# A transformer layer on one core: a buffer for a's scaled copy, an earlier release of a bank, and four pieces of work at other places

### What is the reference?

```python
z   = softmax(mask(q @ k.T / 8)) @ v                # 16 heads, q, k, v from x
x   = layernorm(x + einsum('bqhc,chd->bqd', z, W_out) + b_out)
h   = layernorm(x) * gamma + beta
w1  = (fc1_q - 128) * fc1_scales                     # 256 x 1024
w2  = (fc2_q - 128) * fc2_scales                     # 1024 x 256
out = layernorm(x + 0.5 * (silu(h @ w1 + b1) @ w2 + b2))
```

### What does the change do?

The scaled copy of a goes to a buffer of its own, `a_scaled`, so that it follows the high copy without a wait; `fc1` waits for the SiLU of the chunk two before, no longer for its copies; the constants are worked out at the head of VectorE's feed-forward program; the projection of block 2 stands behind block 0; and the last norm's root of block 6 is taken in block 7, after its chunk 1.

```diff
+        a_scaled = w_lo_all[:, 3 * D:3 * D + 2 * QB].rearrange("p (d t) -> p d t", d=2)
...
+        FIRST_PROJECTED = 0
...
                 if c0 == FFN_PEAK:
-                    w1_p, w2_p, gam_p, bet_p, b1_p = [powers[:, c0 + k:c0 + k + 1] for k in range(5)]
-                    h_bits, a_bits = h_bound[:, 0:1].bitcast(I32), a_bound[:, 0:1].bitcast(I32)
-                    step(nc.vector.tensor_scalar(h_bound[:, 1:2], bet_p, 2.0, None, ALU.mult))
...
-                    step(nc.vector.tensor_scalar(bet_s[:, :], bet[:, :], h_scale[:, :], None, ALU.mult))
                     dve.sem_inc(scaled, 1)
                     dve.sem_inc(ring_read, 1)
                     return
...
+        def projects(i):
+            return FIRST_PROJECTED <= i < TOKB - 2
...
                     pool.wait_ge(act_ready, i * FT + f + 1 + START)
-                    nc.gpsimd.tensor_tensor(a_lo[:, f, :], a_full[:, f % 2, :], a_hi[:, f, :],
-                                            ALU.subtract).then_inc(a_split, 1)
+                    nc.gpsimd.tensor_tensor(a_lo[:, f, :], a_scaled[:, f % 2, :], a_hi[:, f, :], ALU.subtract).then_inc(a_split, 1)
...
                 if i != 1:
-                    pe.wait_ge(wo_read, (1 if i == 2 else i) + START)
+                    pe.wait_ge(wo_read, i + START)
...
             def fc1(i, f):
-                pe.wait_ge(act_ready, i * FT + max(0, f - 1) + START)
+                pe.wait_ge(silu_done, i * FT + max(0, f - 1) + START)
...
-                if more == 2 and i:
+                if projects(i):
                     out_projection(i + 2)
...
             out_projection(1)
             turn(0)
-            out_projection(2)
...
-                    act.wait_ge(silu_done, at)
-                    nc.scalar.activation(a_hi[:, f, :], a_full[:, f % 2, :], ACT.Copy, scale=a_scale[:, :]).then_inc(a_high, 1)
-                    act.wait_ge(a_high, at)
-                    nc.scalar.activation(a_full[:, f % 2, :], a_full[:, f % 2, :], ACT.Copy,
-                                         scale=a_scale[:, :]).then_inc(act_ready, 1)
+                    act.wait_ge(silu_done, at + START)
+                    for dst in (a_hi[:, f, :], a_scaled[:, f % 2, :]):
+                        last = nc.scalar.activation(dst, a_full[:, f % 2, :], ACT.Copy, scale=a_scale[:, :])
+                    last.then_inc(act_ready, 1)
+                    if f == 1 and i and not projects(i - 1):
+                        root(3 * i + 1)
                     if more and f in ROOTS_AT:
                         root(3 * i + 2 + ROOTS_AT.index(f))
-                root(3 * i + 4 if more else 3 * i + 2)
-                if more:
+                if not more:
+                    root(3 * i + 2)
+                elif projects(i):
+                    root(3 * i + 4)
                     preload_silu(i + 1)
...
+            def constants():
+                step = Chain(ffn_consts, 0).done
...
             dve.wait_ge(b2_halved, 1)
+            constants()
             to_norms(0, 0, 0)
```

More of the change, by code:

```diff
@@ L401, in program @@
         preloaded = sem("preloaded")
-        silu_done, a_high = sem("silu_done"), sem("a_high")
+        silu_done, ffn_consts = sem("silu_done"), sem("ffn_consts")
         stored = [sem("stored0"), sem("stored1")]
@@ L1214, in feed_forward_scalar @@
             act.sem_inc(act_ready, START)
+            act.sem_inc(silu_done, START)
             act.sem_inc(preloaded, START)
@@ L1230, in step @@
                                          scale=u_inverse[:, :]).then_inc(silu_done, 1)
-                    act.wait_ge(silu_done, at)
-                    nc.scalar.activation(a_hi[:, f, :], a_full[:, f % 2, :], ACT.Copy, scale=a_scale[:, :]).then_inc(a_high, 1)
-                    act.wait_ge(a_high, at)
-                    nc.scalar.activation(a_full[:, f % 2, :], a_full[:, f % 2, :], ACT.Copy,
-                                         scale=a_scale[:, :]).then_inc(act_ready, 1)
+                    act.wait_ge(silu_done, at + START)
[4 more added lines that the diff above has]
+                        root(3 * i + 1)
                     if more and f in ROOTS_AT:
                         root(3 * i + 2 + ROOTS_AT.index(f))
-                root(3 * i + 4 if more else 3 * i + 2)
-                if more:
+                if not more:
+                    root(3 * i + 2)
+                elif projects(i):
+                    root(3 * i + 4)
                     preload_silu(i + 1)
             def preload_silu(n):
-                act.wait_ge(preloaded, n + START)
+                act.wait_ge(preloaded, sum(projects(i) for i in range(n - 1)) + (n > 0) + START)
                 nc.scalar.activation(preload[:, :], b1_s[:, 0:1], ACT.Silu).then_inc(preloaded, 1)
@@ L1283, in normalise @@
                 return last
+            def constants():
+                step = Chain(ffn_consts, 0).done
+                w1_p, w2_p, gam_p, bet_p, b1_p = [power[:, FFN_PEAK + k:FFN_PEAK + k + 1].bitcast(F32) for k in range(5)]
+                h_bits, a_bits = h_bound[:, 0:1].bitcast(I32), a_bound[:, 0:1].bitcast(I32)
+                step(nc.vector.tensor_scalar(h_bound[:, 1:2], bet_p, 2.0, None, ALU.mult))
+                step(nc.vector.scalar_tensor_tensor(out=h_bound[:, 0:1], in0=gam_p, scalar=32.0, in1=h_bound[:, 1:2],
+                                                    op0=ALU.mult, op1=ALU.add))
+                nc.vector.tensor_scalar(h_power[:, 0:1], h_bits, EXPONENT, None, ALU.bitwise_and)
+                step(nc.vector.tensor_scalar(h_power[:, 1:2], h_bits, EXPONENT, EXPONENT, ALU.bitwise_and, ALU.bitwise_xor))
+                h_p = h_power[:, 0:1].bitcast(F32)
+                nc.vector.tensor_scalar(h_scale[:, :], h_power[:, 1:2].bitcast(F32), 2.0 ** 12, None, ALU.mult)
+                nc.vector.tensor_scalar(u_inverse[:, :], w1_p, h_p, 2.0 ** -14, ALU.mult, ALU.mult)
+                step(nc.vector.tensor_scalar(a_bound[:, 1:2], b1_p, 2.0, None, ALU.mult))
+                step(nc.vector.scalar_tensor_tensor(out=a_bound[:, 0:1], in0=u_inverse[:, :], scalar=2.0 ** 24, in1=a_bound[:, 1:2],
+                                                    op0=ALU.mult, op1=ALU.add))
+                nc.vector.tensor_scalar(a_power[:, 0:1], a_bits, EXPONENT, None, ALU.bitwise_and)
+                step(nc.vector.tensor_scalar(a_power[:, 1:2], a_bits, EXPONENT, EXPONENT, ALU.bitwise_and, ALU.bitwise_xor))
+                nc.vector.tensor_scalar(a_scale[:, :], a_power[:, 1:2].bitcast(F32), 2.0 ** 12, None, ALU.mult)
+                nc.vector.tensor_scalar(o_inverse[:, :], w2_p, a_power[:, 0:1].bitcast(F32), 2.0 ** -15, ALU.mult, ALU.mult)
+                nc.vector.tensor_scalar(gam_s[:, :], gam[:, :], h_scale[:, :], None, ALU.mult)
+                step(nc.vector.tensor_scalar(bet_s[:, :], bet[:, :], h_scale[:, :], None, ALU.mult))
             NORMS, LAST = 9, 3
```

### What does the profiler show before the change?

How to read it: one execution, slowest core, us unless ns; L and a number is a source line. 1 busy time by engine, 2 the same in 40 slices (tenths; PEclk the granted TensorE clock), 3 DMA queues, 4 the chain that set the end, 5 groups by cost and what they waited for, 6 DMA issues and landing times.

```text
span 1811.4 us, 53985 instructions
## 1 busy us (share of the span) xinstructions
PE 1697.7 (94%) x21839; PEld 1153.9 (64%) x21839; DVE 1377.2 (76%) x3200; ACT 1567.0 (87%) x3244; POOL 1359.9 (75%) x833
## 2 busy tenths in 40 slices
PE   4799999999999999999999999989999989788886
PEld 2466666666666666666666666656666666565664
DVE  7979798978787879797989797979697825644443
ACT  3599999999999999999989999979999965657775
POOL 3498989898989898888889898979998971222222
PEclk9999999999999999999999999999999999999998
DMA  4013111111111112151212121201121511132200
GB/s 134 13 23 98 25 48 26 49 25 48 26 48 25 49 25 54 21 169 25 49 24 50 25 52 22 52 20 50 24 50 25 170 37 59 70 117 94 71 12 24
DMA packets 113207, 91.82 MB, mean 51 GB/s; under 512 B 73152, under 2 KB 100032, under 8 KB 111808
## 3 DMA queue, kind: packets, MB, share of 16 engines
q1 hardware_dynamic: 112960, 88.38, 18.0%
HBM read 33.82 MB, written 20.97 MB: 30 GB/s over the span
## 4 chain that ended last, share of the span: by engine, by line
PE 66%; ACT 19%; POOL 5%; DVE 5%; issue 4%; DMA 1%; SPq 0%; DVEq 0%; ACTq 0%
PE psum L1027 10%; PE psum L997 10%; PE psum L1031 10%; PE psum L968 7%; PE psum L1142 7%; PE psum L1055 5%; PE psum L1053 5%; PE psum L1057 5%; ACT p_parts L680 5%; ACT p_full L681 4%; PE psum L982 4%; POOL p_parts L576 4%; ACT kb L1229 2%; ACT p_full L1232 2%; PE psum L1033 1%
## 5 line engine op out<-in xcount | busy, mean ns | idle before, releaser
L576 POOL TENSOR_TENSOR p_parts<-p_full,p_parts 128x1024 f16<-128x1024 f32 (+1 forms) x640 | 1161.2, 1841 | 204.2 <-ACT p_full L681 202.3
L680 ACT ACTIVATE p_parts<-psum 128x512 f16<-128x512 f32 (+3 forms) x1280 | 727.3, 568 | 68.5 <-PE psum L1031 41.7
L681 ACT ACTIVATE p_full<-psum 128x512 f32<-128x512 f32 (+3 forms) x1280 | 734.9, 576 | 0.0
L747 DVE TENSOR_REDUCE row_max<-psum 128x1 f32<-128x512 f32 x768 | 484.6, 682 | 16.0 <-PE psum L997 12.9
L1053 PE MATMUL psum<-v,p_parts 128*128 128x65 f16 x4352 | 487.4, 193 | 7.6 <-POOL p_parts L576 4.7
L1055 PE MATMUL psum<-v,p_parts 128*128 128x64 f16 x4352 | 488.9, 194 | 0.0
L1057 PE MATMUL psum<-v,p_parts 128*128 128x65 f16 x4352 | 486.4, 193 | 0.0
L1053 PEld LDWEIGHTS psum<-v,p_parts 128*128 128x128 f16 x4352 | 406.7, 97 | 84.0 <-POOL p_parts L576 12.3
L1027 PE MATMUL psum<-qa,ka 128*128 128x512 f16 (+3 forms) x1280 | 445.3, 349 | 3.7 <-ACT p_full L681 3.4
L1055 PEld LDWEIGHTS psum<-v,p_parts 128*128 128x128 f16 x4352 | 402.8, 97 | 69.9 <-issue 0.6
L1031 PE MATMUL psum<-qb,kb 128*128 128x512 f16 (+3 forms) x1280 | 444.7, 348 | 2.3 <-DVE qb L760 2.2
(11 more groups left out here) (143 smaller groups left out, 2504.2 us busy)
## 6 DMA issues: line engine op xcount, KB each, us to landing
zT_dram<-z_T SPq DMA_DIRECT2D x16, 1024.0 KB, 4.5
qb<-qa SPq DMA_DIRECT2D x128, 64.0 KB, 2.0
ka<-ka SPq DMA_DIRECT2D x128, 64.0 KB, 1.9
shared_z<-zT_dram SPq DMA_DIRECT2D x4, 2048.0 KB, 8.4
x_hi<-zT_dram SPq DMA_DIRECT2D x4, 2048.0 KB, 8.8
shared_z<-xT_dram SPq DMA_DIRECT2D x8, 512.0 KB, 6.7
x_lo<-x_dram SPq DMA_DIRECT2D x8, 512.0 KB, 9.6
out_dram<-qa SPq DMA_DIRECT2D x8, 512.0 KB, 3.3
```

What stands on the lines that cost most here:

```text
L576: nc.gpsimd.tensor_tensor(p_lo[:, at % NP, cols], p_full[:, at % NP, cols], p_hi[:, at % NP, cols], ALU.subtract).then_inc(probs_split, 1)
L680: nc.scalar.activation(p_hi[:, at % NP, to], lane_bank(a)[:, P * f:QB], ACT.Exp, scale=1.0 / SCORE)
L681: nc.scalar.activation(p_full[:, at % NP, to], lane_bank(a)[:, P * f:QB], ACT.Exp, scale=1.0 / SCORE).then_inc(lane_read, 1)
L747: nc.vector.reduce_max(most, bank, AX.X).then_inc(ring_read, 1)
```

### How long did it take before?

| | before |
|---|---|
| time, median of 3 runs | 1814.26 us (1811.79 to 1815.73) |
| profiled execution, own time | 1813.47 us |
| profiled execution, span | 1811.4 us |
| busy: TensorE, ScalarE, VectorE, GpSimd | 94%, 87%, 76%, 75% of the span |
| chain that ended last, by engine | PE 66%, ACT 19%, POOL 5%, DVE 5%, issue 4% |

### What was predicted before the run?

ScalarE was taken to bound each feed-forward block while it makes a, TensorE between blocks. The terms summed as 7.5 + 1 + 4.5 + 2.5 = 15.5 us won, so 1798.8 us, range 1794.5 to 1804.5.

### What happened to the run time?

Change in run time: -1.5%.

The changed kernel takes 1786.3 us (median of 4 runs, 1782.53 to 1789.2) against 1814.17 us before (4 runs): a ratio of 0.9846, with a 95% interval from 0.9824 to 0.9868. The profiled execution took 1787.09 us; its span is 1785.2 us, 26.2 less than before.

The account below looks back on a forecast made before the run.

Parts of the forecast that it names:

- second copy without a wait, by itself: In each of 64 feed-forward chunks ScalarE's second copy starts 0.14 us sooner: 9.0 us, of which 7.5 were counted.
- constants out of attention: In attention TensorE waited 3.2 us for the constants; at the new place VectorE idles: 2.5 us won.
- third projection behind block 0: Ahead of the first block 6.2 us come back; behind it 10.64 us, less a wait and slow matmuls: 1 us won.
- block 6's last root, taken in block 7: In the last block the SiLU begins near 1775.3 instead of 1779.07 and TensorE's slow stretch goes: 4.5 us won.
- the bank's earlier release: In the feed-forward blocks, said to bring little alone while ScalarE sets the pace; no size given.

### Why was the prediction right in direction and wrong in size?

The main cause of the outcome is one wait taken off ScalarE, between the two scaled copies of each chunk of a. With the second copy held behind the first again, and everything else of the change kept, the kernel took 1804.18 us, 17.9 more than the changed one; by the profiled spans 16.9 of the 26.2 us hang on it. The forecast had 7.5 us for it, since it put what the shorter chunks do at a block's end at nothing. The second largest is the place of the constants: with them back inside attention the kernel took 1794.16 us, 7.9 more, where 2.5 were forecast.

Term by term, with the difference of the profiled spans split by the run that has the whole change but the wait between the copies put back (from before to it 9.3 us, from it to the changed kernel 16.9, of which 0.5 lies in attention, where the two do the same):

| term | forecast, us won | measured, us won |
|---|---|---|
| second copy without a wait, by itself | 7.5 | about 9 |
| GpSimd ahead of VectorE at a block's end | not seen | about 7.3 |
| constants out of attention | 2.5 | 6.4 to 7.6 |
| third projection behind block 0 | 1 | -0.9 to -2.5 |
| block 6's last root, taken in block 7 | 4.5 | 3.1 |

The root was not run alone: its term is read from two stages of the traces. Nor was the bank's earlier release; with the copies waiting, a block in the middle takes 39.02 us as it did before, so there it brings nothing by itself, as forecast.

- **The copies.** The mechanism was right: 0.14 us a chunk. The forecast took 7.5 instead of 9.0 on the ground that the last block leans on TensorE. In the kernel before it does: from the second on, its SiLUs stand 2.56 to 2.93 us apart. In the changed kernel they stand 2.05 us apart there too, but for the gap that holds the root, and putting the wait back made that block with the end 1.9 us longer, where eight chunks make 1.1; the rest goes with a slow stretch of TensorE that came back. The Trainium skill, on "ScalarE: Activation LUTs", section "What ACT_TABLE_LOAD costs", says that back-to-back instructions overlap by about 93 ns. The trace agrees with 0.10 us where the next one need not wait, and shows a gap of 0.04 us where it must; the sum is what the change won.
- **The step that was missing.** The forecast took a block to be what ScalarE saves and let the end of the block run as before. But that end held a race that was decided by 0.04 us. VectorE's subtraction for the next block and GpSimd's last one for this block both follow the same square root: VectorE's by 5.82 us, GpSimd's, behind a table load and two chunks, by about 5.85. Two chunks shorter by 0.13 us each put GpSimd 0.23 us ahead, and its instruction fell from 2.20 to 1.16 us, seven times, on the path. That it is the order, and neither the new buffer nor anything else of the change, is shown by the kernel before with a useless VectorE instruction of 0.29 us added: 1805.3 us against 1812.97, with 37.98 us a block instead of 39.02. The 2.20 us row stood in the trace of the kernel before, at the end of each block: twice what its 57 neighbours take.
- **The constants.** The step "TensorE waited 3.2 us, ScalarE may eat some: 2.5" was mis-sized; it measured 6.4 to 7.6. A second wait of 1.2 us hung on the same delay, and after it TensorE ran at a granted clock of 0.53 for six us, where the changed kernel has 1.00; that cost some 2.5 us more. Nothing was seen to be eaten: attention ended 7.0 to 7.6 us earlier.
- **The projection.** "1 us won" was wrong in sign. Without the shorter copies, but with the bank's earlier release, the stretch up to block 2 grew by 0.9 us; in the changed kernel, with the projection put back ahead of block 0, it shrank by 2.5. Of the 6.2 us that were to come back ahead of block 0, 4.7 did, since TensorE's granted clock fell there to 0.53 after 4.36 us of idle time; behind block 0 the projection cost 7.1. The forecast credited it with filling an idle time of 4.88 us and a slow stretch. `fc1` now waits for the SiLU of a bank and no longer for its two copies, and with the projection back this idle time was 3.38 us, with the clock at 1.00: the earlier release, which the forecast said brings little, had taken most of that credit away.
- **The root.** Block 6 gave the 3.8 us that the forecast read from the first SiLU's start. That the slow stretch of the last block goes came true only together with the shorter copies: with the copies still waiting, TensorE waited 2.34 us behind the moved root and then ran at a granted clock of 0.57 for 3.9 us, and the last block with the end took 0.7 us more than before. So 3.1, where 4.5 were counted.

### What carries over to other kernels?

Before summing a saving, look at what the saving moves: list the rows on the path that take about twice their neighbours' time, and ask which instruction on another engine overlaps each and by how much it won the start. Where VectorE and GpSimd meet at such a place, put the one that is on the path first, if need be by delaying the other. And price a wait of TensorE by the instruction offset behind its slow stretch, not by the wait alone.

### What was not expected of the hardware?

- Which of two instructions started first, VectorE's by 0.04 us or GpSimd's by 0.17 to 0.25 us, decided which of them took 0.8 to 1.04 us longer, the same way in all seven blocks of a run; an added instruction made a kernel 7.7 us faster.
- A VectorE instruction on a single column took 1.92 us, as it overlapped a GpSimd instruction of 2.1 us and ended with it, while neighbours of the same size went through in 0.15 us. At another place, where GpSimd's instruction ended sooner, it took 0.73 us.
- Behind 4.36 us of idle time TensorE's granted clock was 0.53 for the next five us, and 0.60 behind 4.88 us in the kernel before; behind 3.38 us it stayed at 1.00. Yet in the kernel with the copies waiting it fell to 0.57 behind 2.34 us, while behind 2.20 us at the same place of the changed kernel it stayed at 1.00. So the length of the last wait alone does not tell which happens.
